# A fused four-layer block on eight cores: another order of the calls in its tail

### What does this kernel compute?

```python
x = x + attention(x, fside, len)      # 16 heads of 16; keys masked by length, one own key per query; Wo, bo
x = x + layernorm(x + relu(x @ w1[lang] + b1) @ w2[lang] + b2) * gamma + beta
x = x + x @ weight[subj].T + bias[subj]                       # the linear product
scores = tanh(x @ W1 + b1) @ v                                 # pooling
x = x + (softmax(where(mask[kind], scores, NEG)) @ x) / count
```

### What was edited?

The steps before the tail are now written out with their calls' names, in the order that they had. In the tail, on the four compute engines:

- TensorE: the numerators of batch 3 and `h` of batch 2 stand ahead of batch 1's `lin0`; `wo` of batch 3's second half ahead of batch 2's `ad`; `pT` of batch 0 behind `x1T`; `pool` of batch 0 behind `h`; `srep` of batch 1 behind `x2T`.
- VectorE: `nv0` ahead of `x2Tlo`, `x3a` of batch 1 behind the first `aTlo`, both `x1` together, the norm's steps regrouped, `masked` of batch 1 between the two `x2f`.
- GpSimd: the split of batch 3's linear weights behind `xb`; the high part of `w1` ahead of the mask loads, its low part no longer behind `w2`'s high part; `residual(0)` ahead of `x2Tlo`.
- ScalarE: `h` ahead of `x1b`, both `x1Thi` ahead of `th` and `p3T`, `scaled(1)` (batch 1's pooled rows) ahead of batch 2's and 3's exponentials `pe3`.

```diff
 # TensorE
-            step(B - 1, 1, "x2T")
-            step(B - 1, 1, "x1T")
+            step(B - 1, 1, "x2T", "x1T")
+            step(B, 0, "num0", "num1")
+            step(B, 0, "h")
             step(B - 1, 1, "lin0")
-            step(B, 0, "num")
-            step(B, 0, "h")
             last("aT", 0, 2)
             step(B - 1, 1, "lin1")
             last("aT", 1)
-            step(B - 1, 1, "pT")
             last("wo", 0)
+            last("wo", 1)
             step(B, 0, "ad")
-            last("wo", 1)
             last("x1T", 0, 1)
             last("x1T", 1, 1)
-            step(B - 1, 1, "pool")
+            step(B - 1, 1, "pT")
             last("h", 0)
             last("h", 1)
-            step(B, 0, "srep")
+            step(B - 1, 1, "pool")
...
             step(B, 0, "x2T")
+            step(B, 0, "srep")
...
+            step(B, 0, "pT")
             step(B + 1, 1, "srep")
-            step(B, 0, "pT")
 # GpSimd
+            step(B - 1, 1, "linear_split3")
+            step(B, 0, "w1")
+            late_masks()
+            step(B, 0, "w1lo")
+            step(B, 0, "w2", "w2lo")
...
+            residual(0)
             step(B, 0, "x2Tlo")
-            residual(0)
 # ScalarE
+            step(B, 0, "h")
             step(B - 1, 1, "x1b")
-            step(B, 0, "h")
             last("aThi", 0)
             last("aThi", 1)
+            last("x1Thi", 0)
+            last("x1Thi", 1)
             step(B, 0, "th")
             step(B - 1, 1, "p3T")
-            last("x1Thi", 0)
-            last("x1Thi", 1)
...
             step(B, 0, "p3T")
+            scaled(1)
             step(B + 1, 1, "pe3")
             last("pe3", 0)
             last("pe3", 1)
-            scaled(1)
 # VectorE
+            step(B, 0, "nv0")
             step(B - 1, 1, "x2Tlo")
-            step(B - 1, 1, "x3a")
-            step(B, 0, "nv0")
             last("att", 0)
             step(B, 0, "nv1")
             last("att", 1)
             last("aTlo", 0)
-            step(B, 0, "hlo")
+            step(B - 1, 1, "x3a")
             step(B, 0, "x3b")
             last("aTlo", 1)
+            step(B, 0, "hlo")
+            step(B - 1, 1, "r3")
             last("x1", 0)
+            last("x1", 1)
             step(B, 0, "y")
-            last("x1", 1)
...
```

More of the change, by code:

```diff
@@ L310, in block4, with at_work, chosen @@
         block = ctx.enter_context(nc.Block())
[L313 to L318, removed]
+        def at_work(t):
+            return {n: 0 <= t + o < B for n, o in zip("ABCEFG", (2, 1, 0, -1, -2, -3))}
+        def chosen(on, only):
+            return (lambda stage, name: on[stage] and (not only or name in only)), (
+                lambda name: not only or name in only)
         def half(i):
@@ L407, in _, with step @@
             sp.dma_start(mrow_d, mrows.bitcast(F32)).then_inc(saved, 16)
-            def step(t, par, *only, without=()):
-                on = at_work(t, only)
-                go = chosen(on, only, without)
+            def step(t, par, *only):
+                on = at_work(t)
+                go, want = chosen(on, only)
                 odd = 1 - par
@@ L421, in step @@
                     return
-                if on["B"] and not (t == -1):
+                if want("stack_q1") and on["B"] and not (t == -1):
                     stack_q(sp, 1, t + 1, odd)
-                if on["C"]:
+                if want("put1") and on["C"]:
                     maxima_put(sp, 1, t, par)
-                if on["B"] and not (t == -1):
+                if want("stack_k1") and on["B"] and not (t == -1):
                     stack_k(sp, 1, t + 1, odd)
@@ L433, in tokens_load @@
                         sp.dma_start(xsin[odd][:], xsT3[t + 3]).then_inc(sem(f"ld_xs{odd}"), 16)
-                if not t == -1:
+                if want("tokens") and not t == -1:
                     tokens_load()
@@ L751, in step @@
[L751 to L761, removed]
+                    if want("ks"):
+                        pe.wait_ge(sem("qf"), 1)
+                        own_keys()
@@ new lines, in step @@
+                    if want("q"):
+                        queries()
+                    if want("k"):
+                        pe.wait_ge(sem("kf"), 1)
+                        keys_()
+                    if want("ss"):
+                        own_scores()
+                    if want("scores0"):
+                        pe.wait_ge(sem("ones0"), 32)
+                        scores(0)
+                    if want("scores1"):
+                        scores(1)
+                    if want("v"):
+                        free("v")
+                        pe.wait_ge(sem("w_v"), 2)
+                        values("v", xs[odd], W["v"])
@@ new lines, in step @@
+                    if want("scores2"):
+                        scores(2)
+                    if want("scores3"):
+                        scores(3)
+                    if want("vs"):
+                        free("vs")
+                        values("vs", ss[odd], W["v"])
+                    if want("scores4"):
+                        scores(4)
+                    if want("scores5"):
+                        scores(5)
+                    if want("busy5"):
+                        pe.wait_ge(sem("vself"), 1)
+                        keep_busy(5, M[2])
@@ L762, in step @@
+                    if want("scores6"):
+                        scores(6)
+                    if want("bop"):
+                        output_bias()
+                    if want("scores7"):
+                        scores(7)
+                    if want("busy4"):
+                        keep_busy(4, M[2])
                     return
                 if t == 0:
-                    pe.wait_ge(sem("ones1"), 32)
+                    if want("scores0"):
+                        pe.wait_ge(sem("ones1"), 32)
@@ L765, in step @@
                 grouped = t < B - 1
-                if not only:
+                if want("scores0"):
                     scores(0)
                 if t == 0:
-                    pe.wait_ge(sem("bop"), 1)
-                if not only:
+                    if want("scores1"):
+                        pe.wait_ge(sem("bop"), 1)
+                if want("scores1"):
                     scores(1)
@@ L775, in step @@
                 if on["B"]:
-                    own_keys()
-                if not only:
+                    if want("ks"):
+                        own_keys()
+                if want("fold_h"):
                     fold_gate("h")
@@ L787, in step @@
                           lambda r, c: x1T[r][:, c, :]).then_inc(sem("h_pe"), 1)
-                if not only:
+                if want("scores2"):
                     scores(2)
                 if grouped:
-                    scores(3)
-                if go("E", "num"):
+                    if want("scores3"):
+                        scores(3)
+                if go("E", "num0"):
                     queries_back(0)
+                if go("E", "num1"):
                     queries_back(1)
                 if on["A"]:
-                    queries()
-                    keys_()
+                    if want("q"):
+                        queries()
+                    if want("k"):
+                        keys_()
                 if grouped:
-                    fold_gate("ad")
-                if not grouped and not only:
-                    scores(3)
+                    if want("fold_ad"):
+                        fold_gate("ad")
+                if not grouped:
+                    if want("scores3"):
+                        scores(3)
                 if go("G", "srep"):
@@ L820, in step @@
                     last.then_inc(sem("ad_pe"), 1)
-                if not only:
+                if want("scores4"):
                     scores(4)
+                if want("scores5"):
                     scores(5)
                 if on["B"]:
-                    own_scores()
-                if not only:
+                    if want("ss"):
+                        own_scores()
+                if want("fold_pT"):
                     fold_gate("pT")
@@ L838, in step @@
                 if on["C"]:
-                    weighted(0, t, par)
-                if not only:
+                    if want("pv0"):
+                        weighted(0, t, par)
+                if want("scores6"):
                     scores(6)
+                if want("scores7"):
                     scores(7)
+                if want("fold_pool"):
                     fold_gate("pool")
@@ L857, in step @@
                     values("wo", aT, W["o"])
-                if go("F", "x2T") and t < B - 1:
+                if t < B - 1 and go("F", "x2T"):
                     free("x2T")
@@ L947, in last @@
                     end.then_inc(sem("ad_pe"), 1)
+                if name == "idle":
+                    pe.wait_ge(sem("x2f"), done(B - 2, 2))
+                    keep_busy(warm, M[2])
                 if name == "x2T":
@@ L1009, in _ @@
```

(199 more changed lines are left out.)

453 lines of the change are left out of this document (258 added, 195 removed).

### What did one profiled run look like?

One profiled execution on the slowest core, in us unless ns is written; L12 is line 12 of the kernel. 1 busy time (PEld: TensorE's weight loads), 2 busy tenths in 40 slices (PEclk: granted clock), 3 DMA queues, 4 the chain that ended last, 5 costly groups with the idle time before them and its releaser, 6 DMA issues.

```text
span 155.0 us, 3518 instructions; the slowest of 8 cores (148.2 to 155.0 us)
## 1 busy us (share of the span) xinstructions
PE 136.5 (88%) x1177; PEld 113.6 (73%) x1177; DVE 108.1 (70%) x259; ACT 84.6 (55%) x185; POOL 95.2 (61%) x119
## 2 busy tenths in 40 slices
PE   6999799749998989999989999998982999879892
PEld 6999698538875768978967768966651988669671
DVE  5466989866588085697367987429617478698973
ACT  3437221027664296476756867597877066733650
POOL 8816099607695426499964549999699518361030
PEclk9999969986999999999999999999998699999999
DMA  4665536497632845332652000610020510002006
GB/s 140 162 244 174 183 130 212 70 362 247 198 137 56 313 189 171 133 126 84 143 196 64 6 1 1 192 53 2 4 68 0 153 51 6 0 0 68 0 6 203
DMA packets 12202, 17.63 MB, mean 114 GB/s; under 512 B 2272, under 2 KB 9384, under 8 KB 12184
## 3 DMA queue, kind: packets, MB, share of 16 engines
q1 hardware_dynamic: 10064, 11.15, 22.0%
q0 software_dynamic: 1616, 5.85, 12.7%
q10 hardware_dynamic: 504, 0.40, 0.9%
HBM read 9.91 MB, written 1.05 MB: 71 GB/s over the span
## 4 chain that ended last, share of the span: by engine, by line
PE 52%; DVE 16%; issue 10%; DMA 9%; ACT 8%; ACTq 1%; SPq 1%; DVEq 0%
PE M L481 9%; DMA xsin<-in_xsT 6%; PE ST L481 4%; PE PV L481 4%; PE ST L596 4%; PE PV L596 4%; DMA qst<-mT 3%; ACT pt L1324 3%; DVE mx L1718 3%; PE ST L615 3%; PE SN L596 2%; PE M L489 2%; PE SN L708 2%; PE SN L481 2%; PE M L646 1%
## 5 line engine op out<-in xcount | busy, mean ns | idle before, releaser
L1324 ACT ACTIVATE pt<-ST 128x512 f32<-128x512 f32 x26 | 14.6, 602 | 12.3 <-PE ST L615 12.2
L1718 DVE TENSOR_REDUCE mx<-SN 128x2 f32<-128x512 f32 x26 | 16.8, 680 | 3.3 <-PE SN L619 3.2
L1718 DVE TENSOR_REDUCE mx<-M 128x2 f32<-128x512 f32 x18 | 11.8, 684 | 2.1 <-PE M L619 2.1
L615 PE MATMUL ST<-qst,kst 64*128 64x256 f32 x52 | 9.4, 314 | 4.2 <-DMA qst<-mT 3.0
L1051 POOL TENSOR_TENSOR ss<-xsin,ss 128x512 fp32r<-128x512 f32 x3 | 3.8, 1282 | 14.0 <-ACT ss L1297 14.0
L1324 ACT ACTIVATE pt<-M 128x512 f32<-128x512 f32 x18 | 10.2, 600 | 2.8 <-PE M L615 2.1
L615 PEld LDWEIGHTS ST<-qst,kst 64*128 64x128 f32 x52 | 6.3, 185 | 7.0 <-issue 5.5
L1718 DVE TENSOR_REDUCE mx<-ST 128x2 f32<-128x512 f32 x14 | 9.3, 681 | 0.7 <-remote 0.7
L619 PE MATMUL SN<-kst,qst 63*128 63x256 f32 x52 | 9.5, 319 | 0.0
L481 PE MATMUL M<-kst,x2T 128*128 128x320 f32 x20 | 5.1, 371 | 3.4 <-issue 3.1
L1324 ACT ACTIVATE pt<-SN 128x512 f32<-128x512 f32 x14 | 8.0, 607 | 0.1
(11 more groups left out here) (305 smaller groups left out, 449.8 us busy)
## 6 DMA issues: line engine op xcount, KB each, us to landing
qst<-qp SPq DMA_DIRECT2D x18, 128.0 KB
kst<-kp SPq DMA_DIRECT2D x15, 128.0 KB
xsin<-in_xsT SPq DMA_DIRECT2D x3, 512.0 KB, 5.9
xr<-in_x SPq DMA_DIRECT2D x4, 256.0 KB
qst<-aT SPq DMA_DIRECT2D x6, 128.0 KB
kst<-x1T SPq DMA_DIRECT2D x6, 128.0 KB
out<-ob SPq DMA_DIRECT2D x3, 256.0 KB, 2.3
qst<-mT SPq DMA_DIRECT2D x28, 2.0 KB
```

The costliest lines, as they stand in the source:

```text
L615: keys = nc.tensor.matmul(keys_bank(t, 2 * pair + e)[:, half * S:half * S + S], kst[par][lo_:lo_ + MROW + 1, pair, half * P:half * P + P], ...
L1324: nc.scalar.activation(pt[:, g, :, j, :], keys_bank(t, s)[:].rearrange("p (h q) -> p h q", h=2), ACT.Exp, scale=SCALE).then_inc(sem("exp_d ...
L1718: nc.vector.tensor_reduce(out=mx[odd][:, :, 8 * (s // 8) + PH * (1 - s % 2) + s // 2 % PH], in_=rows_bank(t, s)[:].rearrange("p (h k) -> p ...
```

### How fast was the old version?

| | before |
|---|---|
| median of 3 runs (lowest to highest) | 158.91 us (158.05 to 159.25) |
| the profiled execution, its own time | 156.82 us |
| its span on the slowest core (core 0) | 155.0 us |
| PE / DVE / POOL / ACT busy | 88% / 70% / 61% / 55% |
| spans of the eight cores | 148.2 to 155.0 us |

### What happened to the run time?

The edit cost 2.5% of the run time.

| | before | after |
|---|---|---|
| median of 7 runs each, same chips (lowest to highest) | 158.05 us (156.74 to 159.25) | 163.21 us (160.16 to 164.57) |
| the profiled execution, its own time | 156.82 us | 162.02 us |
| its span on the slowest core (core 0 in both) | 155.0 us | 160.1 us |
| spans of the eight cores | 148.2 to 155.0 us | 153.0 to 160.1 us |

The kernel became slower: the ratio is 1.0248, 95% interval 1.0169 to 1.0326. The ratio is smaller than that of the medians (1.033) because it leaves out slow runs: those in which one die was longer at a lower granted clock, or which took over 1.5% more than the kernel's fastest.

A forecast was written before the change was run, and what follows sets the result against it. It took batch 3's dependent chain in the tail to be bound by each engine's written order, not throughput. A gain of 3.4 us less 1.3 lost at the end, about 2.1, gave 156.8 us, range 155.0 to 158.6.

The forecast's parts named there:

- the early gain: Tail, TensorE: batch 3 about 3.4 us earlier after its residual rows, from 1.70, 0.96 and 0.74 us leaving its chain.
- the sum: Whole kernel: 3.4 us gained in batch 3's tail less 1.3 us lost at the end, about 2.1 us faster.
- mask loads: GpSimd, rival: these loads, behind the first weight copy, or VectorE's queue eat the early gain; about 160.6 us, slower 0.09.
- TensorE's wait of 3.06 us: Ahead of batch 1's first linear product: batch 3's numerators and batch 2's adapter product run inside it, 2.66 us together.
- the norm's regrouping: Batch 3's norm in the tail: expected to keep the gain of about 3.4 us.
- The loss at the end: ScalarE scales batch 1's pooled rows before batch 2's exponentials: these begin 1.7 us later, about 1.3 us counted as lost.

### Why was the prediction wrong?

The prediction was 156.8 us, faster; the kernel took 163.21. Two of its steps failed: that nothing changes ahead of batch 3's tail, and that the norm keeps the early gain.

**The largest cause lies outside the sum.** The forecast priced the tail and took the steps ahead of it as unchanged. They keep their order, but a wait in GpSimd's shared helper changed with the tail's: the low part of `w1` no longer waits for the high part of `w2`, in step 2 as well. GpSimd's split and the two instructions behind it then run without a gap, and VectorE's subtraction `earg`, which reads two tiles of SBUF, takes 2.53 to 2.92 us instead of 0.23 to 0.63 on all eight cores. With this one wait put back in the kernel after, the time fell from 163.21 to 160.17 us (ratio to before 1.0146 instead of 1.0248, with intervals that overlap); with this one wait changed in the kernel before, it rose from 158.14 to 160.91 (ratio 1.0146, 1.0077 to 1.0215). The first failed step is therefore the premise of the sum, that what lies ahead of batch 3's tail stays as it is; the prediction read GpSimd's part only as mask loads that might cost some of the early gain.

ScalarE hands the delay on. Of the kernel after, core 7, VectorE's `earg` holds up the factor for the own key, which stands ahead of step 3's exponentials in ScalarE's order (the number in brackets is ScalarE's idle time and what ended it):

```profile
96.36 0.23 ACT L1504 ACTIVATE eself<-earg 128x32 f32<-128x32 f32 x1 [0.96 <-DVE earg L1979]
```

From the start of `earg` to that of batch 3's last weighted sums it is 13.5 to 13.8 us in the kernel before and 15.0 to 15.4 in the kernel after where TensorE keeps its full clock. On some cores it is more: on core 0 it was 16.4, with a granted clock of 0.50, which is 1.2 GHz of 2.4, from 111 to 113 us, behind a TensorE idle time of 1.14 us that waits for VectorE. Such a stretch of lower clock between the two events was there on 10 of 32 cores in the four profiles with the long subtraction, and on none of 32 in the four with the short one. The time of the kernel is that of the slowest core, so a core with such a stretch can set it.

That GpSimd is what holds VectorE's subtraction up rests on the timing: on all eight cores of all eight profiles it ended within 0.06 us of the end of a GpSimd instruction, and a changed GpSimd wait alone turned it from short to long and from long to short. The Trainium skill, page "SBUF — State Buffer", section "SBUF: two separate sides", says that VectorE and GpSimd share one pair of ports as an exclusive lock, which a VectorE operation with two SBUF inputs contends for against a GpSimd operation that reads SBUF, and that the loser blocks. The traces agree as to which instruction is hit: VectorE's subtraction `x`, with one of its two inputs in PSUM, took 0.48 us both times. In length the measurement differs from the page's whole instruction of the winner: VectorE waited over the rest of one GpSimd instruction and three more behind it. Why VectorE gets its turn between the two low parts where a gap of 0.08 us stands ahead of them, and not where there is none, is left open.

**The early gain came, at about its size.** Numerators and `h` were to run within TensorE's wait of 3.06 us, and batch 3 was to be about 3.4 us earlier. Behind the last weighted sums the output product came at 9.3 instead of 12.2 us on core 0, and at 8.8 instead of 12.4 on average over the eight cores. The 3.4 added busy times of instructions that overlap; from start to start the same rows make 2.8, so part of the agreement is luck. With GpSimd's waits, the residual and the scaling put back and the rest of the new order kept, the kernel took 156.70 us against 158.35.

**The norm did not keep it.** The forecast let the norm's regrouping keep the gain; this is the second failed step. GpSimd's `residual(0)`, now ahead of `x2Tlo`, ran during VectorE's two scalings of 128x256, which took 1.39 and 1.36 us instead of 0.41 each; TensorE waited 1.49 us for them (0.40 before). Of the 3.6 us on average 1.5 were left at these transposes. With the residual alone put back, the wait was 0.50 us, and from the last weighted sums to the end the eight cores took 40.4 us on average, against 43.5 with the change and 41.4 before. The time of the kernel does not show this clearly: 161.61 us, 1.6 below after by the medians, but 1.0245 against 1.0248 by the ratios.

**The loss at the end was of the right size, for half of the reason.** The scaling ahead of the exponentials was put at 1.7 us, of which 1.3 were counted. From one pooling product to the next it is 5.45 us instead of 3.82, so 1.63. But two engines hold it: with ScalarE's scaling put back alone, this came down by 0.26 only and the kernel took 164.21 us, because VectorE's new order also has a step that needs the scaled rows (`r3` of batch 2) ahead of the copy `p3T` that the pooling product reads. That move was priced at nothing.

**The new waits had a second price.** Behind the two new idle times of TensorE the clock falls on most of the cores. The stretches of core 7 of the kernel after (busy time of each engine, then the granted clock, the share of DMA and GB/s):

```profile
118.00:132.00 14.00, 11.02 (x77) 9.77 (x76) 12.42 (x34) 6.87 (x18) 9.47 (x15) 0.97 0.28 77
132.00:137.00 5.00, 5.00 (x30) 5.00 (x29) 3.44 (x11) 1.71 (x6) 0.00 (x0) 0.76 0.00 0
137.00:145.00 8.00, 5.70 (x34) 4.49 (x33) 6.27 (x20) 4.28 (x15) 1.26 (x1) 0.98 0.09 30
145.00:149.00 4.00, 4.00 (x13) 3.21 (x12) 0.74 (x2) 0.18 (x1) 0.00 (x0) 0.61 0.03 9
```

TensorE's idle time of 1.48 us ended at 129.55 and that of 2.00 us at 143.07; the stretches behind them have 0.76 and 0.61, a mix of 2.4 and 1.2 GHz. In the second, the pooling product of batch 2 took 3.65 us on this core, and 1.97 on core 2, where the clock was full. From the last weighted sums to the end this core needs 44.23 us instead of 41.01, though its output product comes earlier. The kernel before had such a stretch too, on seven of eight cores, on core 0 with a clock of 0.66 from 120 to 124 us, behind the wait of 3.06 us; the new order took that one away, and two others came later, on five and on six of the eight cores.

**The sum, by medians.** From before (158.05 to 158.4) the new order without its costs goes down by 1.65 to 156.70. The residual and the scaling in their new places add 2.7 (159.37), and GpSimd's changed waits ahead of the tail add 3.8 (163.21), 3.0 of them by the one wait. The sizes are rough: by the ratios to before the waits add less, from 1.0123 to 1.0248 for all of them and from 1.0146 for the one. The prediction had the first of these, of the second only the end of the tail, and nothing of the third.

### What carries over to other kernels?

A wait that is loosened in a helper shared by all steps is a change of every step: price it where each step runs, before pricing the reordering it was loosened for. When two engines slow each other down, look at the duration of instructions whose shape did not change (here 0.6 to 2.9 us for 128x32), ahead of looking at who waits for whom. Here a needless-looking wait of 0.08 us on GpSimd decided whether VectorE got in between, so a new GpSimd order is to be laid against VectorE's two-input instructions of the same microseconds.

### What did the runs show of the hardware?

- A VectorE subtraction of 128x32, 0.165 us at its shortest in the kernel after, took up to 2.92 us, over the rest of one GpSimd instruction and three more that followed without a gap, and ended within 0.06 us of the start of GpSimd's first gap. Where a gap of 0.08 to 0.09 us stood ahead of the GpSimd instruction in which the subtraction began, it took 0.23 to 0.63 us. In both kernels with the one wait changed this held on 8 of 8 cores.
- VectorE's scaling of 128x256 by per-partition values, 0.41 us, took 1.39 and 1.36 us while GpSimd ran an addition and a subtraction of 128x512 (1.27 and 1.33 us), one beside each.
- The same idle time of TensorE, 1.14 us in step 3, was followed by a granted clock of 1.2 GHz on core 0 of the kernel after and by the full clock on core 7. What decides between them stays open.
